# A graph layer's message sum: adding scatters to two tables in memory, or plain scatters ordered by node block and a sum on TensorE

## The edit

There are no tables of sums in memory any more; the sums stay in SBUF (`agg`, which starts as h). The nodes are taken in 49 blocks of 128 (`NB`). The edges are split in three runs of 46, 28 and 24 superchunks. For each run VectorE counts at the start how many edges fall into each (partition, block) and gets from two products with a triangular matrix where each begins in memory, every block rounded up to whole tiles of 128 rows. In the loop VectorE counts a place for each edge, and GpSimd scatters the message, without an add, to that place; the row carries 8 words more, the first of which is the node's number in its block (`ROW` is 264). The unused rows are zeroed by DMA, some at addresses read from the counts. Four tiles (a quad) are read back at a time; VectorE makes a 128x128 matrix of ones and zeros for each tile, TensorE multiplies, and VectorE adds the product to the block that a table names, read into a register. Eight quads go in each of the iterations 26 to 48 (184 in all), and 64 quads follow after the loop. The split of the message in two parts and the equality matrix are gone. The last stage has its sums in SBUF.

```diff
-            def scatter(s, n, q, j):
-                i = j % N_TAB
...
-                wait_past(pool, scat[i], (s * per + j // N_TAB) * 16)
...
-                    out=agg[i], out_offset=bass.IndirectOffsetOnAxis(ap=target[q][:, j:j + 1], axis=0),
-                    in_=summed[q][j // 2][:, (j % 2) * HID:(j % 2 + 1) * HID], in_offset=None, compute_op=ALU.add,
-                ).then_inc(scat[i], 16)
+                    out=by_node, out_offset=bass.IndirectOffsetOnAxis(ap=target[q][:, j:j + 1], axis=0),
+                    in_=mrow[q][:, j, :], in_offset=None,
+                ).then_inc(scat[q][j // 2], 16)
...
+            pool.wait_ge(tab_v, 2)
+            pool.wait_ge(zero_fix, 16 * 8)
+            for b in range(NB):
+                first = pool.value_load(zero_a[0:1, b:b + 1], min_val=0, max_val=(N_TILES + 3 * NB - 1) * P)
+                pool.dma_start(by_node[bass.ds(first, P), :], zeros[:]).then_inc(zero_var, 16)
...
+            def sums(q, slot, half, bank, free):
+
+                pe.wait_ge(pick_ready, q + 1)
+                pe.wait_ge(add_ready, free)
+                for e in range(2):
+                    i = nc.tensor.matmul(bank[:, e * HID:(e + 1) * HID], pick[slot][:, 2 * half + e, :],
+                                         ph[slot][:, 2 * half + e, 0:HID], start=True, stop=True)
+                i.then_inc(seg_ready, 1)
...
+            def rest_of_tables():
+
+                ve.wait_ge(cnt_step, 4 * 8 + 1)
+                for g in (1, 2):
+                    count(g, range(NB))
+                tables(1, (1, 2))
...
             def targets(s, n, q):
...
-                for j in range(8):
-                    i = V.scalar_tensor_tensor(same[q][:, j, :], src_r[q][:, j * P:(j + 1) * P], src_c[q][:, j:j + 1], upto[:],
-                                               ALU.is_equal, ALU.mult, accum_out=n_upto[:, j:j + 1])
...
+                V.tensor_scalar(which[:], src_c[q][:], 7, None, ALU.logical_shift_right).then_inc(cnt_step, 1)
...
+                V.tensor_tensor(is_in[:], spread(which[:], 8, NB), again(iota_f[:, 0:NB], 8, NB), ALU.is_equal).then_inc(cnt_step, 1)
+                V.tensor_tensor(twin[:], spread(which[:], 8, 8), again(which[:], 8, 8), ALU.is_equal).then_inc(cnt_step, 1)
...
+                V.tensor_tensor(terms[:, :, 0:NB], is_in[:], again(run[:], 8, NB), ALU.mult).then_inc(cnt_step, 1)
+                V.tensor_reduce(seen[:], is_in[:].rearrange("p j b -> p b j"), AX_X, ALU.add).then_inc(cnt_step, 1)
...
+                V.tensor_tensor(terms[:, :, NB:NB + 8], twin[:], earlier[:], ALU.mult).then_inc(cnt_step, 1)
...
+                V.tensor_reduce(place[q][:], terms[:], AX_X, ALU.add).then_inc(cnt_step, 1)
+                V.tensor_tensor(run[:], run[:], seen[:], ALU.add).then_inc(cnt_step, 1)
...
+            def picks(q, i, uses):
+
+                slot = i % RING
+                ve.wait_ge(ph_in[slot], 16 * (uses + 1))
+                V.tensor_tensor(pick[slot], ph[slot][:, :, HID:HID + 1].bitcast(I32).to_broadcast([P, 4, P]),
+                                again(iota_f[:], 4, P), ALU.is_equal).then_inc(pick_ready, 1)
+
+            def add(q, half, bank):
+
+                ve.wait_ge(seg_ready, q * 2 + half + 1)
+                for e in range(2):
+                    tile = q * 4 + 2 * half + e
+                    at = ve.value_load(win_row[0:1, bass.ds(tile, 1)], min_val=0, max_val=NB * HID)
+                    node = agg[:, bass.ds(at, HID)]
+                    ve.wait_ge(add_ready, tile + 1)
+                    V.tensor_tensor(node, node, bank[:, e * HID:(e + 1) * HID], ALU.add).then_inc(add_ready, 1)
...
-                    V.tensor_tensor(msg[pair][:], wps[pair][:], hn_g[q][s_half * 2 + pair], ALU.mult).then_inc(msg_ready, 1)
-
-
-                def high(pair):
-                    ve.wait_ge(msg_ready, c * 2 + pair + 1)
-                    V.tensor_copy(msg_p[s_half][pair][0][:], msg[pair][:]).then_inc(mhi_ready, 1)
-
-                def low(pair):
-                    hi, lo = msg_p[s_half][pair]
-                    ve.wait_ge(mhi_ready, c * 2 + pair + 1)
-                    V.tensor_tensor(lo[:], msg[pair][:], hi[:].bitcast(F32), ALU.subtract).then_inc(mlo_ready, 1)
+                    wait_past(ve, scat[q][s_half * 2 + pair], 32 * n2)
+                    V.tensor_scalar(mrow[q][:, tile:tile + 2, HID:HID + 1].bitcast(I32),
+                                    src_c[q][:, tile:tile + 2].rearrange("p (t a) -> p t a", a=1), P - 1, None, ALU.bitwise_and)
+                    V.tensor_tensor(mrow[q][:, tile:tile + 2, 0:HID], wps[pair][:].rearrange("p (t h) -> p t h", t=2),
+                                    hn_g[q][s_half * 2 + pair].rearrange("p (t h) -> p t h", t=2), ALU.mult).then_inc(msg_ready, 1)
...
+            edge_loop(ve, step, 2, {2: rest_of_tables, FIRST[1]: new_run(1), PH_IT: first_picks, FIRST[2]: new_run(2)})
+
+            with ve.Fori(0, QUADS[2] // RING) as it:
+                for i in range(RING):
+                    q = it * RING + Q_FIRST[2] + i
+                    picks(q, i, it + Q_FIRST[2] // RING)
+                    for h in range(2):
+                        add(q, h, (z2 + z3)[(2 * i + h) % 4])
```

More of the change, by code:

```diff
@@ L60 @@
 E_COLS = E_PAD // P
-N_TAB = 2
+NB = -(-N_NODES // P)
+PAD_NODE = NB * P - 1
+ROW = HID + 8
+ENDS = (23, 37, N_SUPER // 2)
+FIRST = (0,) + ENDS[:2]
+SPAN = [2 * (b - a) for a, b in zip(FIRST, ENDS)]
+QUADS = (112, 72, 64)
+Q_FIRST = (0, QUADS[0], QUADS[0] + QUADS[1])
+N_QUADS = sum(QUADS)
+N_TILES = 4 * N_QUADS
+PH_IT = 26
+PER_IT = 8
+RING = 4
 CUTOFF = 10.0
@@ L90, in build @@
         hn_tab = nc.dram_tensor("hn_tab", [N_PAD, HID], F32).ap()
[L91 removed]
+        by_node = nc.dram_tensor("by_node", [(N_TILES + 3 * NB) * P, ROW], F32).ap()
+        tile_d = nc.dram_tensor("tile_d", [8 * P], I32).ap()
         env_d = nc.dram_tensor("env_d", [E_PAD], F32).ap()
@@ L133, in build @@
         a3 = [stage[:, (3 + m) * CHUNK:(4 + m) * CHUNK] for m in range(2)]
[L136 to L141, removed]
+        N_GATH = 16 * HID
+        N_ROWS = N_GATH + 16 * ROW
+        work = sb("work", [P, N_ROWS + 8 * CHUNK])
+        got = work[:, 0:N_GATH].rearrange("p (a n) -> p a n", a=8)
+        hn_g = [[got[:, 4 * i + j, :] for j in range(4)] for i in range(2)]
+        rows = work[:, N_GATH:N_ROWS].rearrange("p (a n) -> p a n", a=16)
+        mrow = [rows[:, 8 * i:8 * i + 8, :] for i in range(2)]
+        tail = [work[:, N_ROWS + i * CHUNK:N_ROWS + (i + 1) * CHUNK] for i in range(8)]
         d_bc = tail[0:2]
@@ L185, in build @@
         a1_p = [[sb(f"a1_p{i}{j}", [P, CHUNK], F32R) for j in range(2)] for i in range(2)]
[L186 to L189, removed]
+        which = sb("which", [P, 8], I32)
+        is_in = sb("is_in", [P, 8, NB])
+        terms = sb("terms", [P, 8, NB + 8])
+        tally = [terms[:].rearrange("p j b -> p (j b)").bitcast(BF16)[:, i * 8 * (NB + 8):(i + 1) * 8 * (NB + 8)] for i in range(2)]
+        earlier = sb("earlier", [P, 8, 8])
+        twin = sb("twin", [P, 8, 8])
+        seen = sb("seen", [P, NB])
+        run = sb("run", [P, NB])
+        place = [sb(f"place{i}", [P, 8]) for i in range(2)]
         target = [sb(f"target{i}", [P, 8], I32) for i in range(2)]
@@ L208, in build @@
         p_step = sem("p_step")
+        grid_in = sem("grid_in")
+        t_const = sem("t_const")
+        tallied = sem("tallied")
+        tab_mm = sem("tab_mm")
+        tab_step = sem("tab_step")
+        zero_step = sem("zero_step")
+        tab_v = sem("tab_v")
+        win_ready = sem("win_ready")
+        win_out = sem("win_out")
+        win_in = sem("win_in")
+        z_done = sem("z_done")
+        zero_fix = sem("zero_fix")
+        zero_var = sem("zero_var")
+        zero_fix2 = sem("zero_fix2")
+        zero_var2 = sem("zero_var2")
+        ph_in = [sem(f"ph_in{i}") for i in range(RING)]
+        pick_ready = sem("pick_ready")
+        seg_ready = sem("seg_ready")
+        add_ready = sem("add_ready")
+        cnt_step = sem("cnt_step")
         pool_pass = sem("pool_pass")
@@ L250, in build @@
         gath = [[sem(f"gath{i}_{j}") for j in range(4)] for i in range(2)]
-        scat = [sem(f"scat{i}") for i in range(N_TAB)]
+        scat = [[sem(f"scat{i}_{j}") for j in range(4)] for i in range(2)]
         sq_ready = sem("sq_ready")
@@ L299, in node_loop @@
         def node_loop(eng, step, extra):
[L301 to L306, removed]
+            for g in range(N_GROUPS + extra):
                 step(g, g // SLOTS, g % SLOTS)
@@ L368, in nodes @@
             def nodes(g, n, slot):
[L369 to L372, removed]
+                wait_past(sp, h_ready, g - 2)
+                sp.dma_start(xg[slot], x_v[g]).then_inc(x_in[slot], 16)
+                if g == 0:
+                    sp.dma_start(bucket, src_grid).then_inc(grid_in, 16)
+                if g == 1:
                     sp.dma_start(dist_c, dist.rearrange("(p c) -> p c", p=P)).then_inc(dist_in, 16)
```

(155 more changed lines are left out.)

342 lines of the change are left out of this document (187 added, 155 removed).

## The program it belongs to

```python
h = relu(layernorm(x))
# _L0_gnn_ref on h:
r = exp(-0.5 * ((d[:, None] - centers) / (abs(widths) + EPS_W)) ** 2) * env[:, None]
r = silu(r @ rbf_w1 + rbf_b1) @ rbf_w2 + rbf_b2
W = silu(r @ filt_w1 + filt_b1)
W = silu(W @ filt_w2 + filt_b2) @ filt_w3 + filt_b3
msg = (h[dst] @ node_w + node_b) * W
agg = segment_sum(msg, src, num_segments=6250)
out = layernorm(h + agg) * ln_g + ln_b
return x + out * sigmoid(out @ gate_w + gate_b)
```

## Baseline

| | |
|---|---|
| median of 3 runs | 3000.68 us (2998.37 to 3002.04) |
| profiled execution: its time, its span | 2996.74 us, 2995.1 us |
| busy: TensorE, VectorE, ScalarE, GpSimd | 2189.1, 1680.3, 1603.6, 2206.6 us |
| granted TensorE clock, mean of the execution | 0.837 |
| memory read and written | 234.68 and 129.64 MB |

### Profiler output for the unedited kernel

How to read it: one execution, slowest core, us unless ns; L and a number is a source line. 1 busy time by engine, 2 the same in 40 slices (tenths; PEclk the granted TensorE clock), 3 DMA queues, 4 the chain that set the end, 5 groups by cost and what they waited for, 6 DMA issues and landing times.

```text
span 2995.1 us, 45025 instructions
## 1 busy us (share of the span) xinstructions
PE 2189.1 (73%) x11486; PEld 1748.9 (58%) x11486; DVE 1680.3 (56%) x4609; ACT 1603.6 (54%) x2624; POOL 2206.6 (74%) x1611
## 2 busy tenths in 40 slices
PE   5977787777777777777778768778768777777536
PEld 4665565565566556556556556556556556656534
DVE  6555555556556556556556556555555555655556
ACT  5755565555555555555555555555555555655312
POOL 0378787887877887887887887887787777888721
PEclk9987888888888888888888888888888888888777
DMA  7866555555556555555556555555556555555468
GB/s 252 238 105 125 108 107 124 111 104 124 111 103 124 111 105 122 110 105 123 111 105 123 111 103 124 110 107 121 109 107 122 110 107 121 111 112 104 79 155 209
DMA packets 239018, 364.77 MB, mean 122 GB/s; under 512 B 63664, under 2 KB 165712, under 8 KB 238992
## 3 DMA queue, kind: packets, MB, share of 16 engines
q0 software_dynamic: 154944, 225.55, 43.7%
q1 hardware_dynamic: 80560, 125.26, 14.0%
q10 hardware_dynamic: 3488, 13.67, 1.2%
HBM read 234.68 MB, written 129.64 MB: 122 GB/s over the span
## 4 chain that ended last, share of the span: by engine, by line
issue 42%; POOL 29%; DMA 19%; DVE 2%; PE 2%; POOLq 1%; ACT 0%; DVEq 0%; ACTq 0%; SPq 0%
POOL work L452 17%; DMA agg<-work,target 17%; POOL agg L472 12%; DMA work<-agg 1%; POOLq L297 1%; DVE own L1009 0%; DVE st L814 0%; PE z3a L750 0%; DVE work L1000 0%; DVE work L992 0%; PE z3b L750 0%; POOLq L461 0%; POOLq L496 0%; PE wa L767 0%; PE wb L767 0%
## 5 line engine op out<-in xcount | busy, mean ns | idle before, releaser
L472 POOL DMA_INDIRECT agg<-work,target x784 | 1329.9, 1696 | 329.0 <-issue 244.5
L452 POOL DMA_INDIRECT work<-hn_tab,dst_c x784 | 850.2, 1084 | 301.7 <-issue 222.7
L750 PE MATMUL z3a<-a_p,f_p 128*128 128x512 f32 x1176 | 466.8, 547 | 304.8 <-DVE a_p L933 292.0
L593 ACT ACTIVATE stage<-z2a,b_sb 128x512 f32<-128x512 f32 x196 | 134.9, 688 | 952.7 <-DVE a_p L933 851.6
L920 DVE TENSOR_TENSOR target<-is_dup,src_c 128x8 int32<-128x8 f32 x98 | 16.4, 167 | 1051.9 <-DMA agg<-work,target 1051.8
L750 PEld LDWEIGHTS z3a<-a_p,f_p 128*128 128x128 f32 x1176 | 284.7, 254 | 484.4 <-issue 429.4
L933 DVE TENSOR_TENSOR a_p<-stage,a_p 128x512 fp32r<-128x512 f32 x784 | 504.9, 687 | 42.4 <-issue 19.9
L702 PE MATMUL z<-work,w_sb 128*128 128x512 f32 x196 | 155.6, 886 | 368.5 <-DVE work L902 368.5
L767 PE MATMUL wa<-f_p,a_p 128*128 128x256 f32 x2352 | 353.3, 296 | 0.0
L767 PE MATMUL wb<-f_p,a_p 128*128 128x256 f32 x2352 | 351.9, 295 | 0.0
L750 PE MATMUL z3b<-a_p,f_p 128*128 128x512 f32 x1176 | 351.4, 440 | 0.0
(11 more groups left out here) (136 smaller groups left out, 3388.6 us busy)
## 6 DMA issues: line engine op xcount, KB each, us to landing
src_r<-src_rows SPq DMA_DIRECT2D x98, 512.0 KB, 3.8
work<-dist SPq DMA_DIRECT2D x196, 128.0 KB
work<-env_d SPq DMA_DIRECT2D x196, 128.0 KB
work<-hn_tab,dst_c POOLq DMA_INDIRECT x784, 3.1
agg<-work,target POOLq DMA_INDIRECT x784
x_sb<-x SPq DMA_DIRECT2D x10, 640.0 KB, 6.7
agg<-own SPq DMA_DIRECT2D x10, 640.0 KB, 4.7
agg<-own POOLq DMA_DIRECT2D x10, 640.0 KB, 8.8
```

The costliest lines, as they stand in the source:

```text
L452: pool.indirect_dma_start(out=hn_g[q][j // 2][:, (j % 2) * HID:(j % 2 + 1) * HID], out_offset=None, in_=hn_tab, in_offset=bass.IndirectOff ...
L472: pool.indirect_dma_start(out=agg[i], out_offset=bass.IndirectOffsetOnAxis(ap=target[q][:, j:j + 1], axis=0), in_=summed[q][j // 2][:, (j ...
L593: act.activation(a2[m], z2[m][:], ACT.Silu, bias=b23_sb[:, m:m + 1])
L750: i = nc.tensor.matmul(z3[m][:], f2_p[wi][:, kk, m * P:(m + 1) * P], a2_p[c1][ai][:, kk, :], start=kk + term == 0, stop=kk + term == 3)
```

## A guess before measuring

GpSimd was taken to set the pace in the edge loop. The terms -230 + 50 + 210 + 40 + 50 - 70 gave +50 us, so 3050 us was forecast, range 2850 to 3290.

## On the chip

Slower: a run takes 18.7% more time than it did.

The changed kernel takes 3555.35 us (median of 4, 3554.14 to 3566.54) against 2999.52 us: a ratio of 1.187, with a 95% interval of 1.185 to 1.188. The forecast of 3050 us had the side right and the size wrong; the measured time lies above its range of 2850 to 3290.

The account below looks back on a forecast made before the run.

Parts of the forecast that it names:

- The scatter side: Edge loop, GpSimd: plain scatter costs like a gather; 26 iterations without summing take 47 us for 55.8, 230 us gained.
- counting and zeroing at the start: Start of the kernel: table counts cost about 40 us, dynamic zeroing on GpSimd ahead of the first gathers about 50.
- the price of the register reads: VectorE, 23 summing iterations: 32 reads and waits each at 0.3 us; iteration 58 us, 50 us lost in all.
- The quads after the loop: After the loop: 64 quads at 0.69 + 4 x 0.65 us each, 210 us with nothing to overlap.
- The gain at the end: Kernel's end: about 70 us gained, with no chain of 3.7 us scatters and no reads of two tables.
- The rival: Summing: reads hide under previous adds, TensorE's clock rises; iterations 52 us, tail 160, about 2860 us; faster by over 0.2%: 0.37.

Follow-up runs that it names:

- the two edits of the hand-over: Changed kernel with sum products going to two banks in turn in the loop and, after it, the next quad's pick made before this quad's adds: 3278.43 us.

## Looking back

### Why the prediction had the side right and the size wrong

**The main cause of the measured loss.** Each of the 992 adds to the sums is to a block whose place VectorE first reads from SBUF into a register, and each read stands in a ring of product, read, add and next product or pick. With the adds sent to fixed blocks, so without the reads, the kernel took 3011.0 us against 3555.4 with them: 544 us, where the whole loss against the kernel before is 556 us. With an address from the loop counter in the place of the read it took 3112.1 us, so the load and the address work around it make up 443 us of that. A part of the 544 us, by an estimate up to 160, is TensorE's clock, which rose once it stood still less: from 0.89 to 0.95 in the loop and from 0.58 to 0.86 after it. The reads are not all that the summing costs: without any summing the kernel took 2460.9 us, so the other 550 us of it use up what the plain scatters win, and without the reads the kernel is level with the one before (3011.0 against 2999.5).

**The scatter side was right, and better than forecast.** The prediction said that a plain scatter would cost GpSimd what a gather costs, that an iteration without summing would take 47 us for 55.8, and that counting and zeroing at the start would give back about 90 us. The plain scatter took 1.09 us, the gather 1.04, the adding scatter had taken 1.71; the iteration took 43.8 us; the counts and the tables made from them held VectorE 41 us (40 forecast), and behind the zeroing the first gather came 60 us later (50 forecast). At iteration 26 the changed kernel was 228 us ahead, where the prediction had it 140 us ahead. With the whole summing left out it took 2460.9 us, 538 us less than the kernel before.

**The step that failed: the price of the register reads, and where they stand.** No row of before had such a read, and the prediction put 0.3 us on it and counted it as more work of VectorE, which put VectorE near 48 us an iteration, TensorE near 51 and the iteration, with the two coupled through one bank, at 58. The busy times came out close: TensorE 55.6 us an iteration, VectorE 41.4 against the 38 that are left of its 48 without the reads. The price of the read did not. Its load alone took 0.30 us, and two address steps of about 0.05 and 0.19 us and a check of 0.02 belong to it, together 0.56 us of VectorE's sequencer, which a busy time doesn't count. With the steps for the wait and for the add's own address, two adds of 0.42 us start 0.91 us apart, where the prediction had about 0.65; with fixed addresses they start 0.45 us apart. And the reads come behind the wait for the product, so they also lengthen the way from TensorE to VectorE and back: about 1 us passes from the end of a product to the first add, TensorE, held up at the single bank, starts its own work late, and VectorE then waits for that. The iterations took 72.4 us: 23 x (72.4 - 58) = 331 us. With the same reads ahead of the wait the kernel took 3321.8 us, so 234 us came from their place alone.

**The quads after the loop were mis-sized by the same step and by a missing one.** For each quad (four tiles that are read back and summed) the prediction had 0.69 us for the pick, the making of the matrices that TensorE multiplies by, and 0.65 for each add: 3.3 us a quad and 210 us, as if TensorE's product ran beside VectorE. It does not: VectorE makes the next pick only after this quad's last add. A quad took 6.85 us, 438 us in all. The product of the first half took 1.86 us in the mean and 2.07 in the median, at a granted clock of 0.58, near the lower of TensorE's two levels, where TensorE had stood still for 3.3 us of every 7; in the loop, at 0.89, most halves took 1.02 to 1.13 us and some 2.07. With the next pick made ahead a quad took 4.09 us with the reads and 2.36 us without them. The prediction's sum missed 228 us here.

**The gain at the end was too large, and a wait was left out.** The prediction had 70 us for the adding scatters that end one behind the other, 3.8 us each, and for the two tables that are no longer read. From the last scatter to the end the old kernel took 137 us, and the new one, from its last add, 120: the last stage gives 17 us. What the chain of scatters gave lies inside the loop's figures and can't be told apart from them. Between the last add of the loop and the first pick after it 29 us pass, in 20 of which VectorE waits for the first quad to be read back; the sum had no term for that.

**The rival hung on a read that hides under the add before it, and on a higher clock.** The read hides in part only: its load starts 0.11 us after the add before, which is done after 0.42 us, but the next add can't start before 0.91, and so 0.48 to 0.57 us of idle VectorE stand in front of each add behind the first in a quad after the loop. The clock did rise in the loop with summing, to 0.89 from 0.84, but fell to 0.58 after it. The price had been named as the one that no row gave, and the range should have been as wide as it: 992 reads at twice the price are 300 us more. On loads into a register the Trainium skill, DMA: Bandwidth & Descriptors, under Latency and other measured facts, gives a floor of about 600 ns for `tensor_load`. This trace shows 297 ns as the shortest and 304 ns as the median on VectorE, half of that; with its address steps, at 0.56 us, the read comes near that figure.

**What is not settled.** The iterations with fixed blocks still take 56.1 us, 12.5 more than those without summing. TensorE is busy 90% of them, and a second bank on top, one that layer 1 also uses, gains 1.6 us; that the fp32 products of the sum are the rest is argued from that, and no kernel with cheaper products, or with a second bank of the sum's own, was run. Nor did any run hold the clock while the reads went, so its share in the 544 us is an estimate. Nor were the two edits of the hand-over, in the loop and after it, run apart from each other; they act in separate stretches and are told apart by those.

### What to carry to other kernels

When an address moves from a DMA descriptor to an engine's register, count the reads, and price one read as load plus address steps (here 0.56 us of the sequencer, and 0.91 us from one add of 0.42 us to the next). Put such reads ahead of the wait for the data, and look for the ring in which they stand: two engines that both have room and wait for each other are the sign of it. Work that is left for after a loop needs its own overlap; here the pick of the next quad ahead of this one's adds took a quad from 6.85 to 4.09 us.

### What the runs showed that was not expected

- An address worked out from a loop counter costs little in its own step (57 ns), but the kernel with it was still 101 us slower than with fixed addresses, 0.1 us for each add: two adds start 0.56 us apart against 0.45.
- A second bank for the sums, which looked like the cure for 355 us of waiting for the bank, gave 99 us in the loop, and 37 once the reads were gone: the wait for the bank went, and the waits for picks grew. It was layer 1's bank, so that a bank of the sum's own might give more is open.
- The summing cost 1094 us, though it made VectorE busy for only 544 us more (1967.2 against 1423.3) and TensorE for 652 (2620.7 against 1968.7, some of it at the lower clock). Register work isn't counted as busy: the busy times of a page don't show it, and VectorE seemed to have room.
